# A four-layer graph network: attention sums kept in PSUM, distances from node-layout factors, a late bias, variance arithmetic on GpSimd, and new orders

## What was changed

- The attention output is divided, added to its residual and normalised in its PSUM bank, which now comes free after the norm and not after the division.
- The bias of layer 3 is one product over 33 rows (high part in row 0, low part in row 32) and enters PSUM just ahead of layer 3, on banks F, G, H and D.
- The coordinates of layer 2 come out of the message product as three more columns. GpSimd makes 21 factor columns per node and side from them, TensorE transposes these, ScalarE copies them out as fp32r, and the distances are one fp32r product. The product of coordinates and its three ScalarE rows go.
- Epsilon and scale of every variance move from VectorE to GpSimd, ahead of the root there.
- Graph 2 of layer 0 has its maxima subtracted by TensorE and no longer by GpSimd.
- All lists are put in a new order; other banks are used throughout.

```diff
-SUBTRACT = [["pe", "pe", "pool", "pool"],
+SUBTRACT = [["pe", "pe", "pe", "pool"],
             ["pe", "pool", "pool", "pool"]]
...
             def back01(a, g, name):
                 pe.wait_ge(sem(f"l{a}_agg"), g + 1)
-                dst = claim(name, f"o{a}", f"l{a}_att", g)
+                dst = claim(name, f"o{a}", f"l{a}_x", g)
...
-            def places(g, name):
-                dst = claim(name, "s", "l2_se", g)
-                pe.matmul(dst[0:96, 0:N], c("wse"), x2T[g], start=True, stop=True).then_inc(sem("l2_s_full"), 1)
...
                 for t in range(NT):
-                    mm = pe.matmul(dst[:, t * P:(t + 1) * P], x2T[g][:, t * P:(t + 1) * P], c("wmsg"),
+                    mm = pe.matmul(dst[:, t * MS:(t + 1) * MS], x2T[g][:, t * P:(t + 1) * P], c("wmsg", 0, MS),
                                    start=True, stop=True)
...
+            def turn_factors(g, name):
+                pe.wait_ge(sem("l2_factors"), g + 1)
+                dst = claim(name, "factors", "l2_factorsT", g)
+                for side in range(2):
+                    for t in range(NT):
+                        mm = pe.transpose(dst[0:TERMS, side * N + t * P:side * N + (t + 1) * P],
+                                          factors[g][:, t, side, :].bitcast(F32), ident)
+                mm.then_inc(sem("l2_factors_turned"), 1)
...
             def distances(g, name):
-                pe.wait_ge(sem("l2_se"), g + 1)
+                pe.wait_ge(sem("l2_factorsT"), g + 1)
                 for t in range(NT):
-                    mm = pe.matmul(dst[:, t * N:(t + 1) * N], seL[g][:, t * P:(t + 1) * P], seR[g],
+                    mm = pe.matmul(dst[:, t * N:(t + 1) * N], factorsT[g][:, t * P:(t + 1) * P], factorsT[g][:, N:2 * N],
                                    start=True, stop=True)
...
             def bias_rel(g, name):
-                pe.matmul(dst[:, 0:NT * P], ones_row[:], brel_hi[:], start=True, stop=False, skip_group_check=True)
-                pe.matmul(dst[:, 0:NT * P], ones_row[:], brel_lo[:], start=False, stop=False, skip_group_check=True)
+                pe.matmul(dst[:, 0:NT * P], ones_rows[:], brel[:], start=True, stop=False, skip_group_check=True)
...
             # ScalarE
-            def distance_rows(g):
-                act.activation(se[g][0:3, :, :], s[0:3, :].unsqueeze(1).broadcast_to([3, 2, N]), ACT.Identity,
-                               bias=c("bse")[0:3, :])
-                act.activation(seL[g][32:35, :], s[32:35, :], ACT.Square, bias=c("bse")[32:35, :])
-                act.activation(seR[g][64:67, :], s[64:67, :], ACT.Square, bias=c("bse")[64:67, :])
+            def copy_factors(g):
+                act.wait_ge(sem("l2_factors_turned"), g + 1)
+                act.activation(factorsT[g][:], place["factors", g, None][0:TERMS, :], ACT.Copy).then_inc(sem("l2_factorsT"), 1)
...
             # GpSimd, root(k, g, t)
                 gp.wait_ge(sem(f"l{k}_stats"), count(g, t))
+                if k == 2:
+                    gp.tensor_scalar(twice, raw, 1.0 + EPS, 4.0 * EPS * EPS, ALU.mult, ALU.add)
+                    link(gp.tensor_scalar(once, raw, 0.25, EPS, ALU.mult, ALU.add))
+                else:
+                    if k == 3 and t is None:
+                        gp.tensor_scalar(twice, mean, -1.0, 0.0, ALU.mult, ALU.add)
+                    link(gp.tensor_scalar(once, raw, 1.0, EPS, ALU.mult, ALU.add))
                 last = gp.tensor_tensor(rstd, var, mhalf[:, 0:kinds * n].rearrange("p (k t) -> p k t", k=kinds), ALU.pow)
...
+            def distance_factors(g):
+                gp.wait_ge(sem("l2_msg_b"), g + 1)
+                place_, square, both = (msg[g][:, :, a:b] for a, b in ((D, MS), (MS, MS + SE), (D, MS + SE)))
+                left, right = factors[g][:, :, 0, :], factors[g][:, :, 1, :]
+                link(gp.tensor_tensor(square, place_, place_, ALU.mult))
+                link(gp.tensor_copy(left[:, :, 0:2 * SE], both))
+                high = left[:, :, 0:2 * SE].bitcast(F32)
+                gp.tensor_tensor(left[:, :, 2 * SE:4 * SE], both, high, ALU.subtract)
+                gp.tensor_tensor(right[:, :, 5 * SE:7 * SE], both, high, ALU.subtract)
+                gp.tensor_copy(left[:, :, 5 * SE:6 * SE], place_)
+                gp.tensor_copy(right[:, :, 0:4 * SE].rearrange("p t (k e) -> p t k e", k=2)[:, :, :, 0:SE],
+                               place_.unsqueeze(2).broadcast_to([P, NT, 2, SE]))
+                gp.tensor_copy(right[:, :, 4 * SE:5 * SE], square).then_inc(sem("l2_factors"), 1)
...
             # VectorE, moments(k, g, src, t)
-                link(last)
-                if k == 2:
-                    dve.tensor_scalar(twice, var, 1.0 + EPS, 4.0 * EPS * EPS, ALU.mult, ALU.add)
-                    last = dve.tensor_scalar(once, var, 0.25, EPS, ALU.mult, ALU.add)
-                else:
-                    if k == 3 and t is None:
-                        dve.tensor_scalar(twice, mean, -1.0, None, ALU.mult)
-                    last = dve.tensor_scalar(once, var, EPS, None, ALU.add)
                 last.then_inc(sem(f"l{k}_stats"), 1)
...
             # VectorE, divide, finish0 and finish1
-                ins = dve.tensor_tensor(att[g].rearrange("p t (h d) -> p (t h) d", d=DH),
-                                        o[:, 0:N].rearrange("p (k d) -> p k d", d=DH),
-                                        rden.unsqueeze(2).broadcast_to([P, NT * HEADS, DH]), ALU.mult)
-                ins.then_inc(sem(f"l{a}_att"), 1)
-                dve.wait_ge(sem(f"l{a}_att"), g + 1)
+                by_head = o[:, 0:N].rearrange("p (k d) -> p k d", d=DH)
+                link(dve.tensor_tensor(by_head, by_head, rden.unsqueeze(2).broadcast_to([P, NT * HEADS, DH]), ALU.mult))
+                return tiles(o)
...
-                link(dve.tensor_tensor(y1a[g], att[g], xb1[g][:], ALU.add))
-                link(dve.scalar_tensor_tensor(y1b[g], y1a[g], 0.5, y1a[g], ALU.mult, ALU.max))
-                link(dve.tensor_tensor(y01[g], y1b[g], x1[g][:], ALU.add))
-                moments(1, g, y01[g])
+                link(dve.tensor_tensor(y1a[g], y, xb1[g][:], ALU.add))
+                link(dve.scalar_tensor_tensor(y, y1a[g], 0.5, y1a[g], ALU.mult, ALU.max))
+                link(dve.tensor_tensor(y, y, x1[g][:], ALU.add))
+                moments(1, g, y)
...
             # TensorE's list, layer 3
-            gate_low(1, 3); convolve_root(1); relate(0, name="D"); relate(1, name="H"); convolve3(0)
+            gate_low(1, 3); bias_rel(0, name="F"); bias_rel(1, name="G"); bias_rel(2, name="H"); bias_rel(3, name="D")
+            relate(0, name="E"); convolve_root(0); convolve_root(1); relate(1, name="B"); back2(3, t=0, name="E")
```

More of the change, by code:

```diff
@@ L26 @@
 FOLDS = TAPS // 2
+SE = 3
+MS = P + SE
+TERMS = 7 * SE
 WARM_UP = 8
-SUBTRACT = [["pe", "pe", "pool", "pool"],
+SUBTRACT = [["pe", "pe", "pe", "pool"],
             ["pe", "pool", "pool", "pool"]]
@@ L108, in build @@
         stat = [[sb(f"stat{k}_{g}", [P, 12 * NT]) for g in range(B)] for k in range(4)]
-        se = per_graph("se", [96, 2, N])
-        seL, seR = [t[:, 0, :] for t in se], [t[:, 1, :] for t in se]
+        factors = per_graph("factors", [P, NT, 2, TERMS], F32R)
+        factorsT = per_graph("factorsT", [TERMS, 2 * N], F32R)
         x_parts, xnmp_parts = halves("x2T", N), halves("xnmp", N)
@@ L138, in build @@
         aggT = in_area(0, 2 * N)
[L139 to L140 removed]
+        y1a = tiled(in_area(4 * N, N))
         near = tiled(in_area(HALF, NT * N))
@@ L148, in build @@
         parity_gap = [v.rearrange("p (k i) -> p k i", k=2) for v in in_area(5 * N, 2 * SW)]
-        msg = tiled(in_area(HALF + 5 * N, N))
+        msg = [v.rearrange("p (t d) -> p t d", t=NT) for v in in_area(HALF + 4 * N + 2 * PAD + 2, NT * (MS + SE))]
         xconv = in_area(HALF + 6 * N, N)
@@ L350, in conv1, with message @@
                 pe.matmul(dst[:, 0:N], c("conv1"), x2T[g], start=True, stop=True).then_inc(sem("l2_conv1_full"), 1)
-            def places(g, name):
+            def message(g, name):
                 pe.wait_ge(sem("l2_xT"), g + 1)
@@ L550, in _ @@
[L550 to L559, removed]
@@ L565, in _ @@
[L565 to L569, removed]
@@ new lines, in _ @@
+            spread(0, 0, 2, name="B"); spread(0, 1, 2, name="F"); turn_scores(0, 1, 0, name="C"); place_bias(name="D")
+            spread(0, 0, 3, name="E"); spread(0, 1, 3, name="A"); aggregate(0, 0, name="C")
+            turn_scores(0, 0, 1, name="B"); turn_scores(0, 2, 1, name="D"); turn_scores(0, 0, 2, name="F")
+            back01(0, 0, name="E"); turn_scores(0, 1, 1, name="B"); turn_scores(0, 2, 2, name="C")
+            turn_scores(0, 1, 2, name="G"); turn_scores(0, 3, 1, name="H"); turn_scores(0, 3, 2, name="B")
@@ new lines, in _ @@
+            turn_x1(0, name="H"); aggregate(0, 1, name="D"); project(1, 0, name="H"); back01(0, 1, name="D")
+            spread(1, 1, 0, name="H"); spread(1, 0, 0, name="A"); turn_scores(0, 0, 3, name="B")
```

(110 more changed lines are left out.)

149 lines of the change are left out of this document (62 added, 87 removed).

## The computation

```python
# x: (32, 256, 128) f32, adj: (32, 256, 256) of 0 and 1
x = layernorm(x + L0(x, adj)); x = layernorm(x + L1(x, adj))
x = layernorm(x + L2(x, adj)); x = layernorm(x + L3(x, adj))

# L0, L1: attention of 4 heads, D = 32 per head (L1 adds adj * we to the scores, then bias, leaky relu, residual)
e = e_i[:, :, :, None] + e_j[:, :, None, :]
e = where(e > 0, e, 0.2 * e);  e = where(adj > 0, e, NEG_INF)
out = softmax(e) @ h

# L2: 17-tap convolution and a distance-weighted sum of messages, joined by a GRU cell
h = relu(bn1(conv1d_1(x.T)));  x_conv = relu(bn2(conv1d_17(h)) + x.T).T
s = x @ w_se.T + b_se                                  # 3 coordinates per node
dist = sq[:, :, None] + sq[:, None, :] - 2 * s @ s.T   # sq = sum(s * s)
A = exp(-dist) * adj
x_nmp = A @ relu(x @ w_msg.T + b_msg)
return gru(concat(x_conv, x_nmp), x)

# L3
h = layernorm(x) * gamma + beta
return x + relu(adj @ h @ W_rel + b_rel + h @ W_root)
```

## Where the time went without the edit

| what | before |
|---|---|
| median of 3 runs (range) | 135.5 us (135.11 to 135.68) |
| profiled execution, its own time | 135.42 us |
| span of the slowest core (all cores) | 133.6 us (130.7 to 133.6) |
| busy in the span: PE, DVE, ACT, POOL | 117.4, 100.6, 91.3, 64.1 us |
| chain that ended last: PE, DVE, ACT, POOL | 60%, 14%, 14%, 4% |
| L843, GpSimd's shift of scores | 40 instructions, mean 515 ns |
| L855, GpSimd's root of a variance (128x2) | 13 instructions, mean 752 ns |

### Profiler output for the unedited kernel

The page is one execution under the profiler, slowest core; times in us unless marked ns, Lnnn a source line. Parts: engine busy times, 40 slices in busy tenths (PEclk is TensorE's granted clock), DMA queues, the critical chain, the costliest instruction groups (busy, mean ns, idle before and its releaser), DMA issues.

```text
span 133.6 us, 3070 instructions; the slowest of 8 cores (130.7 to 133.6 us)
## 1 busy us (share of the span) xinstructions
PE 117.4 (88%) x1012; PEld 100.6 (75%) x1012; DVE 100.6 (75%) x392; ACT 91.3 (68%) x204; POOL 64.1 (48%) x126
## 2 busy tenths in 40 slices
PE   6939999986999498988999999999999999998650
PEld 6829987564685395766577799999999999997540
DVE  0279998877389999499999595645468874699992
ACT  3129999999669699997999862564642535761551
POOL 7700644699959996999994003010003300034261
PEclk9999999997799999999999999999999999999995
DMA  3999974111000000000000000000000000000013
GB/s 67 202 313 315 314 272 129 63 35 51 0 0 0 0 7 0 0 5 0 0 0 5 0 0 7 0 2 0 0 5 0 0 0 0 5 0 0 15 43 102
DMA packets 3759, 6.54 MB, mean 49 GB/s; under 512 B 416, under 2 KB 2592, under 8 KB 3616
## 3 DMA queue, kind: packets, MB, share of 16 engines
q1 hardware_dynamic: 3312, 5.96, 14.6%
q10 hardware_dynamic: 432, 0.39, 1.6%
HBM read 5.83 MB, written 0.52 MB: 48 GB/s over the span
## 4 chain that ended last, share of the span: by engine, by line
PE 60%; DVE 14%; ACT 14%; issue 6%; POOL 4%; POOLq 0%; DVEq 0%
ACT area L589 9%; DVE area L984 4%; PE bank_D L320 4%; PE bank_H L525 3%; PE bank_H L302 3%; ACT area L596 3%; POOL area L843 3%; DVE area L942 2%; DVE stat L925 2%; PE bank_D L415 2%; PE bank_F L415 2%; PE bank_F L424 2%; PE bank_F L416 2%; PE bank_D L416 2%; PE bank_D L424 2%
## 5 line engine op out<-in xcount | busy, mean ns | idle before, releaser
L855 POOL TENSOR_TENSOR stat<-stat,mhalf 128x2 f32<-128x2 f32 (+2 forms) x18 | 14.1, 786 | 37.2 <-DVE stat L932 30.7
L589 ACT ACTIVATE area<-area,he 128x256 f32<-128x256 f32 x64 | 26.9, 503 | 2.1 <-DVE small L984 2.0
L843 POOL TENSOR_SCALAR area<-area,small 128x256 f32<-128x256 f32 x40 | 19.9, 515 | 5.9 <-ACT area L589 3.5
L785 POOL TENSOR_TENSOR w_lo<-w_raw,w_hi 128x256 fp32r<-128x256 f32 x13 | 9.2, 745 | 0.1
L942 DVE TENSOR_SCALAR x<-area,stat 128x128 f32<-128x128 f32 x16 | 7.3, 498 | 0.6 <-POOL stat L855 0.6
L302 PE MATMUL bank_H<-cst,area 128*128 128x128 f32 x40 | 7.0, 281 | 0.8 <-ACT area L596 0.6
L302 PE MATMUL bank_B<-cst,area 128*128 128x128 f32 x28 | 5.0, 277 | 2.1 <-DVE small L984 1.9
L320 PE MATMUL bank_D<-area,he 128*32 128x256 f32 x64 | 4.9, 430 | 1.9 <-ACT area L596 1.9
L302 PEld LDWEIGHTS bank_H<-cst,area 128*128 128x128 f32 x40 | 4.8, 145 | 2.2 <-issue 1.9
L925 DVE BATCH_NORM_STATS2 stat<-area 128x6 f32<-128x128 f32 x24 | 5.9, 286 | 0.4
L596 ACT ACTIVATE area<-bank_H 128x512 f32<-128x512 f32 x10 | 6.0, 598 | 0.1
(11 more groups left out here) (418 smaller groups left out, 419.9 us busy)
## 6 DMA issues: line engine op xcount, KB each, us to landing
w_raw<-in_consts SPq DMA_DIRECT2D x1, 1664.0 KB, 13.4
adjT<-in_adjT SPq DMA_DIRECT2D x4, 256.0 KB, 3.0
adj<-in_adj SPq DMA_DIRECT2D x3, 256.0 KB, 6.8
cst<-in_consts SPq DMA_DIRECT2D x1, 697.0 KB, 8.9
x<-in_x SPq DMA_DIRECT2D x4, 128.0 KB, 9.0
out<-area SPq DMA_DIRECT2D x3, 128.0 KB, 1.7
xT<-in_xT ACTq DMA_DIRECT2D x2, 128.0 KB, 4.8
adj<-in_adj SPq DMA_DIRECT2D x2, 128.0 KB, 5.5
```

The lines of the kernel that those rows point to most:

```text
L589: last = act.activation(low[g][:, hp, t, h, :], sc[g][:, hp, t, h, :], ACT.Prelu, bias=he[g][:, t, at:at + 1], alpha=SLOPE)
L785: last = gp.tensor_tensor(w_lo[:, at:at + step], w_raw[:, at:at + step], w_hi[:, at:at + step].bitcast(F32), ALU.subtract)
L843: last = gp.tensor_scalar(low[g][:, hp, t, h, :], low[g][:, hp, t, h, :], 1.0, small[a][g][:, 2, at:at + 1], ALU.mult, ALU.add)
L855: last = gp.tensor_tensor(rstd, var, mhalf[:, 0:kinds * n].rearrange("p (k t) -> p k t", k=kinds), ALU.pow)
```

## Measured

New time over old: 0.9668, so faster.

The changed kernel takes 131.04 us (median of 4 runs) where the kernel before takes 135.31 us beside it. The ratio is 0.9668 with a 95% interval of 0.9631 to 0.9704, so it is 3.3% faster. One of the four runs, 145.33 us with one die's cores at a granted clock of 0.82 to 0.85, is in the median and not in the ratio. The profiled execution took 131.17 us, and its slowest core spans 129.4 us (all cores 126.9 to 129.4).

What follows compares the result with a forecast made beforehand. Prediction: engines alternate before 76 us, TensorE bounds about 76 to 116 us, VectorE leads from 120 us. 135.5 - 2.3 (full part) - 0.4 (end) - 0.5 (ahead) = 132.3 us, range 129.6 to 135.2.

Steps and rivals of the forecast that it cites:

- Ahead of the convolution: Before about 76 us: four freed banks and epsilon operations off VectorE, against sixteen more transposes and longer-held banks; net gain 0.5 us.
- The transposes: Before about 76 us: sixteen more transposes on TensorE cost about 1.8 us, partly in its idle time.
- The sums in PSUM: Before about 76 us: banks held until the norm count against the gain, with no size of their own.
- The wait of 1.9 us on a bank: Before about 76 us: this wait on a bank VectorE still reads shows that banks bind there.
- The full stretch: About 76 to 116 us, TensorE full: cheaper coordinates and distances save 0.77 us per graph, 2.3 us for three graphs.
- The fp32r distances: In the full TensorE part: two products of 256 columns at 0.12 us each, 0.24 us per graph.
- The end: From 120 us, VectorE leading: about fourteen small VectorE operations leave, part returning as GpSimd operations before roots; gain 0.4 us.
- The way to a slower time: First pair's longer distance path delays the convolution 3 to 4 us, TensorE idles: 136.5 us; chance of slower overall 0.12.

## Afterwards

### Why the prediction was right in its total and wrong in its terms

The prediction gave 132.3 us, 3.2 us less than before. Measured were 131.04 us and a ratio of 0.9668, which is 4.3 to 4.5 us less. It put 2.3 us of gain into the stretch where TensorE is full, 0.4 us into the end and 0.5 us ahead of the convolution. The trace shows 0.7, 0.05 and 3.1 us. That the total came within 1.3 us is luck: 1.6 us too much in the middle and 0.35 us too much at the end stood against 2.6 us too little ahead of the convolution.

**The main cause of the gain.** Three parts take work off VectorE and GpSimd, in lists arranged for them: epsilon and scale moved from VectorE to GpSimd, the attention sums normalised in PSUM, and one graph's shift of scores moved from GpSimd to TensorE. In the new kernel, undoing them singly raised the ratio from 0.9668 to 0.9836, 0.9746 and 0.9806. Undoing all three raised it to 1.0052, with the new orders, distances, late bias and banks still in. So the three are worth 5.2 us (0.0384 of 135.3), more than the whole gain, and the rest of the change without them is 0.5% slower than the kernel before.

**They need an order made for them.** With the same three parts, the late bias and eight banks in the old orders (and the old distances), the ratio was 1.0026. The convolution then began 1.7 us earlier, but the end grew from 15.65 to 18.4 us. By the trace 1.8 us of chain there are TensorE's: the late bias (eight products, 1.15 us) and one graph's root products (0.64 us), now behind the last gate product. The rest, about 0.9 us by difference, falls to GpSimd, where three roots stood in a row, each with two added operations of about 0.2 us. With epsilon moved only in layers 0 and 1, and the bias made one product (0.67 us for four graphs), the end took 17.0 us and the ratio was 0.9927. In the new orders moving all of epsilon shortens the end by 0.8 us. By these readings the sign of a part is set by its list; the share of 0.9 us is read from traces, since no run moved epsilon alone in the old orders. As far as tried, the parts give 0.7% without the new orders, the new orders (with the new distances, late bias and banks) nothing without the parts, and all together 3.3%. Which single move in the lists matters most was not tried, and no run has the old distances in the new orders, so the 0.7 us of the middle stretch are read from the traces alone.

**Ahead of the convolution: four banks and the epsilon operations, less sixteen transposes, for a net 0.5 us.** This is the step that failed most, in several terms.

- The transposes were booked as a cost of up to 1.8 us, in part idle time, and nothing was booked for the eight GpSimd operations of 0.5 us that they replace. With the shift back on GpSimd the kernel was 1.38 points slower (1.9 us). The chain does run along GpSimd's list behind its first root, but the delay did not come through that list: GpSimd sat idle for 1.4 us ahead of the root. TensorE waited 1.6 to 1.7 us on every core for the first four operations, because its new list has the transposes that need them ahead of the ones that the first root's statistics wait for; that root came 1.5 us later in the median of the cores. The old list has these two the other way round, so the 1.9 us is a price in the new list. The rows of the kernel before could not show it: there the chain runs on ScalarE between 23.6 and 31.0 us.
- The sums in PSUM were booked only as a bank that is held longer. With the sums in SBUF again the kernel was 0.78 points slower (about 1.05 us). A norm tile took 345 ns at its median and up to 772 from SBUF (524 in the mean), and 400 to 411 from PSUM. The Trainium skill, "SBUF — State Buffer", section "Who interferes with whom", says that VectorE's second port pair is shared with GpSimd as an exclusive lock; these spreads fit that, but no run here shows the lock itself.
- The wait of 1.9 us on a bank that VectorE still read was taken as a sign that banks bind. With the bias late and all eight banks in turn, and nothing else changed, the convolution began only 0.7 us earlier and the kernel was 0.5% slower. That wait is gone in the changed kernel, but a wait of 1.8 us on GpSimd's shift stands on the same kind of call.

**The full stretch: 0.77 us for each of three graphs.** The mechanism was right and the size was not. The four transposes cost 0.44 us, as forecast. The fp32r distances were priced at 0.24 us from convolution products of 0.12 us each, and take 0.43 us. The saving is 0.58 us per graph. Also, one coordinate product of 0.43 us belonged ahead of the stretch, and the gathering of the first graph, 0.87 us on the chain before, has moved behind the first convolution product. Three graphs of 0.59 us for distances against 0.44 us for transposes, two coordinate products of 0.43 us out, the gathering in and one state product of three passes (0.36 us) out make about 0.8 us (1.77 - 1.32 + 0.86 - 0.87 + 0.36). The root products of graph 0 left the stretch as well (0.36 us from their first start to the next product), which would make 1.2 us. Measured were 0.7 us; the other 0.5 us is not accounted for.

**The end: 0.4 us.** The end did not change (15.65 and 15.60 us). The part itself works there: with epsilon back on VectorE the end takes 16.4 us. So the rest of the new end costs about 0.75 us that epsilon on GpSimd gives back; the forecast booked the part and not the rest.

**The way to a slower time: a convolution that starts 3 to 4 us later behind the longer distance path.** It did not happen in the new orders, where it starts 3.1 us earlier. With the new distances put at the old places it started 7.6 us later. Of that TensorE waited 1.3 us for the factors and 0.7 us for their copies, but also 3.3 us in a stall that the placing of one small product had made, and the granted clock fell to 0.5 in that stall and stayed there for 6.8 us; so the risk was real, but its size stays open.

### What to carry to other kernels

Price a part by what waits for it at its place in the new lists, not by the busy time of its engine: eight operations off GpSimd were worth 1.9 us although GpSimd was idle ahead of its next root, because TensorE's list had what needs them ahead of what the chain needs. Moving small operations from a busy engine to a quiet one pays only where the quiet engine's list is spread out; with three roots in a row the same move cost about 0.9 us by the trace. When parts and a new order come together, test both crosses (new parts in old orders, old parts in new orders) before giving the gain to either.

### What the runs showed of the hardware

- Two fp32r products of 21 rows and 256 columns take 0.43 us on the chain, while fp32r products of 128 rows and 256 columns follow each other at 0.12 us. Around them, in the changed kernel (start, length in us, both products in the one line):

```profile
72.26 0.28 PE L404 MATMUL bank_H<-x2T_lo,w_hi 128*128 128x256 f32 x1
72.47 0.50 PE L389 MATMUL bank_C<-factorsT 21*128 21x256 f32 x2
72.90 0.39 PE L431 MATMUL bank_G<-stream_hi,sum_lo 128*128 128x256 f32 x1
73.12 0.28 PE L432 MATMUL bank_G<-stream_hi,sum_hi 128*128 128x256 f32 x1
```

  The pair starts 0.21 us behind the product ahead of it, its second product (275 ns long, to the end of the line at 72.97 us) 0.22 us behind the first, the next product 0.21 us behind that (it takes 0.39 instead of 0.28 us), and the one after it again 0.22 us later. Products of 128 rows are 0.12 us apart. So each of the four steps is about 0.1 us longer, into the pair, inside it and out of it; why was not tried.
- A GpSimd operation on 128x1 or 128x2 values takes 0.19 us in most cases (up to 0.33 in the changed kernel), and a root of 128x2 values 0.70 us in most (up to 0.92), so the two operations added ahead of a layer 2 root lengthen it by about 0.5 us with the pauses between them (0.53 us from the first operation to the root in the chain of the kernel with new parts in old orders).
